# Two of eight basis products moved from the message stage into the propagation before it

## The diff under test

The propagation also multiplies its normalised rows by bases zero and one and stores rows of 384 values (the row and two products) instead of 128. It has four output buffers and eight u buffers, and its store stands last in ACT's step. The message stage gathers these wide rows, makes six bases instead of eight on PE, and takes bases zero and one from the gathered rows on DVE. PSUM is laid out anew, with one bank for the high bases of each tile; POOL's additions go to DVE, whose first two products of a tile also add two of ACT's parts. The weights of the bases are loaded in the setup. In all stages a second half of the index list is loaded at the start, and waits on it are added. The other convolution that calls the same function keeps its form.

```diff
...
+    y1_t, yz_t, y2_t, msg_t = (table(n) for n in ("y1_t", "yz_t", "y2_t", "msg_t"))
+    x3_t = table("x3_t", XW)
     agg_t = table("agg_t", D + 1)
...
         ones_h = hold("ones_h", [P, P], BF16)
...
+                    weight(relw[:, h * B // 2:(h + 1) * B // 2, :],
+                           rel_w[h * B // 2:(h + 1) * B // 2].rearrange("b d o -> d b o"))
                 sp.wait_ge(lists_f, 1)
...
+                pool.wait_ge(idx_in[place // HALF], (q - place - HEAD) * (16 // UNROLL) + 16 * (1 + place // HALF))
...
-                    out=tabs[0][:, m * G + t, 0:D], out_offset=None, in_=tabs[1][:, :],
...
           bias_form = keep is None
+          Y = 2 if bias_form else 4
+          U = 4 if bias_form else 8
...
-            yo = [sb(f"yo{i}", [P, G, D]) for i in range(2)]
+            u = [sb(f"u{i}", [P, G, D]) for i in range(U)]
+            yo = [sb(f"yo{i}", [P, G, D if bias_form else XW]) for i in range(Y)]
+            xT = [] if bias_form else [sb(f"xT{i}", [P, G * P]) for i in range(2)]
             small = lambda n: [sb(f"{n}{i}", [P, G]) for i in range(2)]
             st = [sb(f"st{i}", [P, G, 6]) for i in range(2)]
...
+            if not bias_form:
+                xTp, pp = ps("xTp", [P, G * P]), [ps(f"pp{i}", [P, G, MOVED * D]) for i in range(2)]
+                turned, xT_ready, p_done, p_low, p_high = (sem(pre + n) for n in ("turned", "xT_ready", "p_done",
+                                                                                  "p_low", "p_high"))
             (turn, sel_ready, sums_ready, xr_ready, v_ready, mix, stat, rs_ready, nm_ready, y_ready,
...
+            TURN, PROD, TAKE, STORE = (NORM, NORM, NORM, 9) if bias_form else (9, 9, 10, 11)
+            DEEP = HEAD if bias_form else HEAD + UNROLL
 
             @block.sync
...
+                    if not bias_form and on(TURN):
+                        q, b = s - TURN, (m - TURN) % Y
+                        pe.wait_ge(y_ready, G * (q + 1))
+                        if on(TURN + 1):
+                            pe.wait_ge(xT_ready, q)
+                        for t in range(G):
+                            ins = nc.tensor.transpose(xTp[:, t * P:(t + 1) * P], yo[b][:, t, 0:D], ident[:])
+                        ins.then_inc(turned, 1)
                     if on(SUM):
...
+                    if not bias_form and on(PROD):
+                        q, b = s - PROD, (m - PROD) % 2
+                        pe.wait_ge(xT_ready, q + 1)
+                        if on(PROD + 2):
+                            pe.wait_ge(p_low, q - 1)
+                            pe.wait_ge(p_high, q - 1)
+                        for t in range(G):
+                            ins = nc.tensor.matmul(pp[b][:, t, :], xT[b][:, t * P:(t + 1) * P],
+                                                   relw[:, 0:MOVED, :].rearrange("p b d -> p (b d)"), start=True,
+                                                   stop=True)
+                        ins.then_inc(p_done, 1)
+                sweep(step, SUM if bias_form else PROD, DEEP)(pe)
...
-                    if on(STORE):
-                        q, b = s - STORE, (m - STORE) % 2
-                        act.wait_ge(y_ready, G * (q + 1))
-                        act.dma_start(grouped(to_t, q), yo[b][:]).then_inc(y_out[b], 16)
                     if on(NORM):
-                        q, b, c = s - NORM, (m - NORM) % 2, (m - NORM) % 4
...
                         act.wait_ge(nm_ready, 2 * (q + 1))
-                        if on(NORM + 2):
-                            act.wait_ge(y_out[b], nth(q - 2, b, 2))
-                        for t in range(G):
-                            nc.scalar.activation(yo[b][:, t, :], u[c][:, t, :], ACT.Identity, bias=nm[b][:, t:t + 1],
-                                                 scale=rd[b][:, t:t + 1]).then_inc(y_ready, 1)
+                        if on(NORM + Y):
+                            act.wait_ge(y_out[b], nth(q - Y, b, Y))
+                        for t in range(G):
+                            nc.scalar.activation(yo[b][:, t, 0:D], u[c][:, t, :], ACT.Identity, bias=nm[d][:, t:t + 1],
+                                                 scale=rd[d][:, t:t + 1]).then_inc(y_ready, 1)
+                    if not bias_form and on(TURN):
+                        q, b = s - TURN, (m - TURN) % 2
+                        act.wait_ge(turned, q + 1)
+                        if on(TURN + 2):
+                            act.wait_ge(p_done, q - 1)
+                        nc.scalar.copy(xT[b][:], xTp[:]).then_inc(xT_ready, 1)
...
-                    act.wait_ge(y_out[b], 16 * NG // 2)
+                    if not bias_form and on(TAKE):
+                        q, b, y = s - TAKE, (m - TAKE) % 2, (m - TAKE) % Y
+                        act.wait_ge(p_done, q + 1)
+                        nc.scalar.copy(yo[y][:, 0:G // 2, D:XW], pp[b][:, 0:G // 2, :]).then_inc(p_low, 1)
+                    if on(STORE):
+                        q, b = s - STORE, (m - STORE) % Y
+                        act.wait_ge(y_ready, G * (q + 1))
+                        if not bias_form:
+                            act.wait_ge(p_low, q + 1)
+                            act.wait_ge(p_high, q + 1)
+                        act.dma_start(grouped(to_t, q), yo[b][:]).then_inc(y_out[b], 16)
+                sweep(step, STORE, DEEP)(act)
+                for q in range(NG - Y, NG):
+                    act.wait_ge(y_out[q % Y], nth(q, q % Y, Y))
 
...
                 def step(s, m, on):
+                    if not bias_form and on(TAKE):
+                        q, b, y = s - TAKE, (m - TAKE) % 2, (m - TAKE) % Y
+                        dve.wait_ge(p_done, q + 1)
...
+                        q, b, c, w = s - MIX, (m - MIX) % 2, (m - MIX) % U, (m - MIX) % 4
                         dve.wait_ge(v_ready, G * (q + 1))
                         dve.wait_ge(xr_ready, G * (q + 1))
-                        if on(MIX + 4):
...
-          SLOTS = 4
+          SLOTS = RING
...
+
+            xs = sb("xs", [P, SLOTS * G, XW])
...
-            xT_p = [ps(f"xT_p{i}", [P, G * P]) for i in range(2)]
-            hot_p, coef_p = ps("hot_p", [P, 512]), ps("coef_p", [P, 512])
-            rel = [ps(f"rel{i}", [P, B, D]) for i in range(2)]
+            xT_p, small_p = ps("xT_p", [P, G * P]), ps("small_p", [P, 512])
+            hot_p, coef_p = small_p[:, 0:P], small_p[:, P:P + G * B]
+            low_p = [ps(f"low{i}", [P, 512]) for i in range(2)]
+            high_p = [ps(f"high{i}", [P, B - DV, D]) for i in range(G)]
...
-            HOT, TURN, COEF, REL, REST, FINAL, STORE = 1, 2, 3, 4, 5, 6, 7
-            WEIGHTS = 11
+            HOT, TURN, COEF, REL, FINAL, STORE = 1, 2, 3, 4, 5, 6
+            WEIGHTS = 9
...
                         if on(SLOTS):
                             pool.wait_ge(turned, s - SLOTS + 1)
+                            pool.wait_ge(acc, DV * G * (s - SLOTS + 1))
                             pool.sem_inc(turn, 1)
-                        idx_gather(pool, s, m, slot, sidx, (xs, x3_t), idx_in, src_in[slot], turn)
-                    if on(REST):
-                        q, w = s - REST, (m - REST) % 4
-                        pool.wait_ge(scaled, (B - DV) * G * (q + 1))
-                        half = parts[w][:, 0:2, :, :]
-                        nc.gpsimd.tensor_tensor(half, half, parts[w][:, 2:4, :, :], ALU.add).then_inc(rested, 1)
-                sweep(step, REST)(pool)
+                        idx_gather(pool, s, m, slot, sidx, (xs, x3_t), idx_in, src_in[slot], turn, XW)
+                sweep(step, 0)(pool)
...
                         pe.wait_ge(src_in[slot], base[slot] + nth(q, slot, SLOTS, 16 * G))
-                        if on(TURN + 2):
-                            pe.wait_ge(xT_ready, q - 1)
-                        for t in range(G):
-                            ins = nc.tensor.transpose(xT_p[b][:, t * P:(t + 1) * P], xs[:, slot * G + t, :], ident[:])
+                        if on(TURN + 1):
+                            pe.wait_ge(xT_ready, q)
+                        for t in range(G):
+                            ins = nc.tensor.transpose(xT_p[:, t * P:(t + 1) * P], xs[:, slot * G + t, 0:D], ident[:])
                         ins.then_inc(turned, 1)
                         pe.wait_ge(hot_ready, q + 1)
                         if on(TURN + 1):
                             pe.wait_ge(hotT_ready, q)
+                        if on(TURN + 2):
+                            pe.wait_ge(coef_ready, q - 1)
+                        else:
+                            pe.wait_ge(folded, 2)
                         pe.sem_inc(passed, 1)
-                        nc.tensor.transpose(hot_p[0:G * R, 0:P], hot[b][:].rearrange("p t r -> p (t r)"),
+                        nc.tensor.transpose(hot_p[0:G * R, :], hot[b][:].rearrange("p t r -> p (t r)"),
                                             ident[:]).then_inc(turned_hot, 1)
-                    if on(COEF):
+                    def coefficients():
```

(116 more changed lines are left out.)

68 lines of the change are left out of this document (28 added, 40 removed).

## The program it belongs to

```python
# third layer: propagation, then x = layernorm(x + relu-form)
agg = segment_sum(x[src] * norm[:, None], dst, n)
h = (1.0 - ALPHA) * agg + ALPHA * x
x = layernorm(x + (x + relu(h)))
# fourth layer: a message for every edge, R = 16 relations, B = 8 bases
w_rel = (comp @ weight.reshape(B, -1)).reshape(R, 128, 128)
srcs  = alphas[rels] * (x @ w_rel[rels])[src]
vrps  = zeros.at[dst].add(srcs)
vrps  = vrps.at[dst].add((x @ update)[dst])
x = layernorm(x + relu(vrps))
```

## The kernel as it stood

| what | value |
|---|---|
| median of 3 runs | 3717.24 us (3715.04 to 3718.26) |
| the profiled execution's own time | 3718.38 us |
| its span in the trace | 3716.7 us |
| busy share of the span | PE 83%, DVE 69%, ACT 66%, POOL 66% |
| sums of the propagation, first to last | 1983.9 to 2487.2 us |
| traffic | 468.78 MB, 125 GB/s over the span |

### Its profile

One profiled execution on the slowest core, in us unless ns is written; L12 is line 12 of the kernel. 1 busy time (PEld: TensorE's weight loads), 2 busy tenths in 40 slices (PEclk: granted clock), 3 DMA queues, 4 the chain that ended last, 5 costly groups with the idle time before them and its releaser, 6 DMA issues. The chain is left out here.

```text
span 3716.7 us, 93920 instructions
## 1 busy us (share of the span) xinstructions
PE 3077.5 (83%) x18787; PEld 2436.1 (66%) x18788; DVE 2570.1 (69%) x9547; ACT 2437.6 (66%) x7362; POOL 2459.9 (66%) x2287
## 2 busy tenths in 40 slices
PE   0899999949999995767664667758999999979997
PEld 0788888838888884766664666654444444438997
DVE  4588888854334433777784777765888888867887
ACT  0477777746666664777774777765666666646777
POOL 3766666436666645777756777748888888845665
PEclk9999999979999997888887888878999999989998
DMA  2344444325444434777764555542222222236775
GB/s 55 84 119 121 119 117 116 108 81 136 133 133 132 132 100 126 205 208 199 204 174 111 156 152 154 147 125 63 68 63 67 64 66 68 63 81 180 221 225 167
DMA packets 757874, 468.78 MB, mean 126 GB/s; under 512 B 69908, under 2 KB 726079, under 8 KB 757663
## 3 DMA queue, kind: packets, MB, share of 16 engines
q1 hardware_dynamic: 435806, 208.66, 20.3%
q0 software_dynamic: 63296, 129.40, 13.5%
q10 hardware_dynamic: 258560, 128.39, 12.0%
HBM read 311.03 MB, written 154.25 MB: 125 GB/s over the span
## 5 line engine op out<-in xcount | busy, mean ns | idle before, releaser
L463 PE MATMUL gcn_sums<-gcn_ring,gcn_sel 128*128 x3344 | 523.9, 300 | 233.2 <-DMA gcn_ring<-yz_t,gcn_idx 52.2
L1441 PE MATMUL msg_rel<-msg_relw,msg_xsT 128*128 128x512 f32 x1568 | 704.9, 601 | 4.5 <-DVE msg_odd L1541 4.2
L463 PEld LDWEIGHTS gcn_sums<-gcn_ring,gcn_sel 128*128 128x128 f32 x3344 | 469.7, 210 | 252.6 <-issue 249.4
L1486 ACT ACTIVATE msg_parts<-msg_rel,msg_coef 128x128 f32<-128x128 f32 x1568 | 447.0, 368 | 275.2 <-PE msg_rel L1441 275.2
L404 POOL DMA_INDIRECT gin_ring<-in_x,gin_idx x352 | 388.6, 1104 | 193.8 <-PE gin_sums L467 107.2
L1441 PEld LDWEIGHTS msg_rel<-msg_relw,msg_xsT 128*128 128x128 f32 x1568 | 288.7, 190 | 344.3 <-issue 235.3
L501 DVE TENSOR_TENSOR gcn_sel<-dst_win,gcn_line 128x1024 f32<-128x1024 f32 (+1 forms) x222 | 254.3, 1155 | 333.0 <-PE gcn_sums L463 328.4
L463 PE MATMUL appnp_sums<-appnp_ring,appnp_sel 128*128 x1672 | 309.4, 318 | 186.1 <-DMA appnp_ring<-y_t,appnp_idx 63.1
L404 POOL DMA_INDIRECT gcn_ring<-y_t,gcn_idx x352 | 332.0, 943 | 186.2 <-PE gcn_sums L463 95.8
L404 POOL DMA_INDIRECT msg_xs<-x_t,msg_sidx x352 | 371.7, 1056 | 93.8 <-issue 85.3
L404 POOL DMA_INDIRECT gcn_ring<-yz_t,gcn_idx x352 | 347.9, 988 | 107.3 <-issue 100.9
(11 more groups left out here) (232 smaller groups left out, 7705.4 us busy)
## 6 DMA issues: line engine op xcount, KB each, us to landing
y_t<-gin_yo ACTq DMA_DIRECT2D x98, 256.0 KB
gcn_yin<-y_t SPq DMA_DIRECT2D x98, 256.0 KB, 3.0
yz_t<-gcn_yo ACTq DMA_DIRECT2D x98, 256.0 KB
gcn_yin<-yz_t SPq DMA_DIRECT2D x98, 256.0 KB, 5.8
gcn_rin<-y_t SPq DMA_DIRECT2D x98, 256.0 KB, 5.4
y_t<-gcn_yo ACTq DMA_DIRECT2D x98, 256.0 KB
appnp_yin<-y_t SPq DMA_DIRECT2D x98, 256.0 KB
x_t<-appnp_yo ACTq DMA_DIRECT2D x98, 256.0 KB
```

The lines of the kernel that those rows point to most:

```text
L463: ins = nc.tensor.matmul(sums[t], sel[:, i * G + t, :], rows[:, bass.ds(((where[t] + i) & last) * (D + 1), sums[t].shape[-1])], start=(i = ...
L1441: ins = nc.tensor.matmul(rel[t % 2][:, h * B // 2:(h + 1) * B // 2, :].rearrange("p b d -> p (b d)"), xsT[:, c, t * P:(t + 1) * P], relw[: ...
L1486: nc.scalar.activation(parts[c][:, i - DV, t, :], rel[t % 2][:, i, :], ACT.Copy, scale=coef[:, c, t, i:i + 1]).then_inc(scaled, 1)
```

## Expected

It took POOL's gathers to pace the propagation and PE to bind the messages (99.5 us of 100). Terms: 3717 - 93 (messages, early weights) + 68 (propagation, drain) = 3692 us; predicted 3695 us, range 3640 to 3755.

## On the chip

The edit cost 3.6% of the run time.

The changed kernel takes 3854.44 us (median of 4 runs, 3848.16 to 3855.11) beside 3717.75 us of the kernel before: 1.0361 times as long, 95% interval 1.0349 to 1.0374, 137 us slower. The span of the profiled execution went from 3716.7 to 3852.8 us, 136 us.

What follows compares the result with a forecast made beforehand.

Steps and rivals of the forecast that it cites:

- the sum: Whole kernel: 3717 us, less 93 us for the messages and early weights, plus 68 us for propagation and drain, gives 3692 us.
- 93 us won in the messages and before them: Messages: 0.9 us less in each of 98 groups, 88 us, plus 5 us for weights loaded early.
- 68 us lost in and behind the propagation: Propagation: 56 us more at 5.7 us a group, plus 12 us of longer drain.
- 7.2 us a group forecast: Messages: expected pace of a group after the change, 0.9 us less than before, 88 us less over 98 groups.
- The mechanism: Messages: PE's hot transpose waits for ACT's coefficient copy, behind the last tile's four parts; PE stalls some 0.8 us.
- PE's own work, forecast at 6.3 us: Messages: two of eight bases leave PE, a quarter of 7.2 us, so PE needs 6.3 us a group.
- 5.7 us a group forecast: Propagation: expected pace of a group after the change, against 5.13 us before; 56 us more.
- with three engines near 5.3 us I take 5.7: Propagation: PE, ACT and POOL each need 5.2 to 5.4 us a group, so the stage takes 5.7 us.
- ACT's work was priced at 5.4 us a group: Propagation: two copies of 601 ns on ACT's 3.95 us, plus the store's issue, make 5.4 us a group.
- PE's work was sized well, at 5.2 us a group: Propagation: PE gains four transposes and four products, 2.4 us in all, and needs 5.2 us a group.
- 12 us more less 5 us for the early weights: Between propagation and messages: a drain longer by 12 us, against 5 us saved by loading the weights early.
- The strongest way to slower: Propagation: ACT, PE and transfers block one another, 6.3 us a group, 115 us more; messages give 70; 3760 us; slower overall 0.27.

## Review

### Why the prediction was wrong

I forecast 3695 us (the sum gave 3692), 22 us faster, with 93 us won in the messages and before them, and 68 us lost in and behind the propagation. The kernel is 137 us slower, at 3854.4 us. The main cause is the order of two entries in ACT's list of instructions, not the work that the change adds. The store of each group's rows went to the end of ACT's step, and the copy of the coefficients stood behind the last tile's work. With the store first in ACT's step in both stages that share the function, the coefficients copied after the third of four tiles, and all else of the change in place, the kernel takes 3639.5 us, 0.978 of the kernel before. Of the 162 us between the sum and the result, 65 lie in the messages, 50 in the convolution, 29 in the propagation and 16 behind it.

- **The messages, 7.2 us a group forecast, 7.78 measured (23 us less, not 88).** The mechanism was named, PE's small transpose waits for ACT's coefficient copy behind the last tile's parts, and priced too low, at 0.8 us. With the copy moved ahead of the fourth tile's parts, and nothing else altered, the kernel took 3733.1 us and the stage ran at 6.53 us a group, so the wait costs 1.25 us. PE's own work, forecast at 6.3 us, was right to 0.2 us. The wait took 123 of the 147 us that fewer bases give (786 to 639 us).
- **The convolution was left out of the sum.** The forecast named two stages as touched, the propagation and the messages. The convolution uses the propagation's function, and its store, too, went to the end of ACT's step. With two buffers the next step begins by waiting for that store: ACT's wait went from 4.5 to 152.2 us and the stage lost 50 us. With the convolution's store alone put back the kernel took 3803.7 instead of 3854.4 us.
- **The propagation, 5.7 us a group forecast, 6.0 measured (85 us more, not 56).** The forecast priced the engines' added work, "with three engines near 5.3 us I take 5.7", and had no term for the wait of ACT for its own store. ACT's work was priced at 5.4 us a group, the store's issue included, and is 4.7; the rest of its 6.0 us is waiting. The store of 768 KB stands last in the step and lands 3.6 us or more after its issue (3.9 in the middle, 5.25 in one step looked at), and the next instruction needs a buffer that it frees: 106 us of waiting. PE's work was sized well, at 5.2 us a group: in a kernel that makes all products but stores only the row (256 KB a group, and so leaves two bases out of the messages) the stage took 524.6 us, 5.35 us a group, with PE busy for 383.5 of 400 us. That is 64 us less than with the full store. So at most 21 us of the 85 are the added work.
- **The first place of the store gives back only part of it.** With the full store at the first place in both stages the kernel took 3760.6 us and the propagation 552.1 us, 36 us less than with the store last (4 of them came already with the convolution's store alone put back); with the narrow store at the first place the propagation took 548.3 us, 24 us more than with the narrow store last. The traces show why: at the first place the store waits for the copy that ACT has just made, and ACT stands idle for 0.74 us a group in front of the normalisation, which with its work is all of its time. No run takes this wait away.
- **The gap before the messages, forecast at 12 us more less 5 us for the early weights, was 23 us more.** With the full store first the gap was 57.1 us instead of 65.0, with the narrow store last 54.4, before 42.1. The rest, two more steps and a wider pipeline among it, is not separated.
- **The strongest way to slower** was told as ACT, PE and the transfers blocking one another in the propagation, 3760 us. It was nearer in time, though still 94 us short, and partly in kind. Yet it left out the convolution, and in the messages it allowed 70 us where 23 came.
- The traffic itself costs little. In the messages twice the traffic changes nothing (762.7 us at about 135 GB/s, 762.1 at 68), while PE's wait for the copy sets their pace, and with the store first the propagation takes 552.1 us with the full store and 548.3 with the narrow one.

Open: what the propagation takes when the store waits neither for its own landing nor for ACT's last copy.

### What to carry to other kernels

For every buffer that a store frees, count what lies in program order between the store and the instruction that next needs the buffer, and hold the store's landing time against that stretch, not against the step; do so for every stage that shares the function. Look also at what the store itself needs: directly behind the copy that fills its buffer it holds its engine up. Where two engines share a PSUM bank, put the copy that frees the bank as early in the reader's list as its input allows: behind a tile's worth of unrelated work it cost here 123 of the 147 us that the saved products gave.

### What the runs showed of the hardware

A store of 256 KB landed 2.5 us after its issue in one step. Of the stores of 768 KB that ACT waited for, the shortest took 3.6 us, half up to 3.9 us, and one in the upper part 5.25 us, at about 220 GB/s of traffic. A transfer whose conditions are met early is issued ahead of ACT's compute: the store's record at 2401.63 in the kernel after stands before ten compute instructions that precede it in the list, so its place is less late than the list says. Advanced Engine Details and Errata in the Trainium skill, section "Engine Queue Depths", gives ScalarE a queue of eight; the ten seen here are near that and above it, and no run here varies it. A transfer that needs the compute instruction directly ahead of it costs ACT 0.74 us of idle time a group, with the record of the transfer 0.21 to 0.24 us behind the end of that instruction. POOL's gathers in the messages took 1036 ns for rows of 1536 bytes and 1037 ns for rows of 512 bytes, in kernels that differ in the width of these rows alone, so three times the bytes of a row cost POOL nothing there; with the coefficients copied earlier, at the faster pace, the wide rows took 1107 ns. A record of a product with 256 columns took 419 ns and one with 512 columns 596 ns, means that include overlap; by stage, two bases of eight were worth 1.5 us a group (786.1 less 639.6 us over 98 groups), where a quarter of the products' 7.2 us is 1.8 us.
